# A split attention kernel: fourteen maxima of the second unit before the first scores, the last unit of the full attentions in two halves

## The edit

Fourteen maxima of the second unit (AHEAD) are placed before the first score pair, in all four attentions; after the first four of them (EARLY) comes the step that turns and sends the first unit's rows. In the three full attentions the last unit is replaced by two units of 256 queries. A halved unit has 32 maxima and 16 slots; one of its score pairs holds all four heads at 256 queries, made by four products of 256 columns, and its exponential is still 128 by 1024. Its copy, turning and division cover its 256 queries.

```diff
+    LEAD, EARLY, AHEAD = 9, 4, 14
 
     def __init__(self, causal):
         self.causal = causal
-        self.units = [(g, NC - 1 - k if g % 2 else k) for g in range(NG) for k in range(NC)]
...
+        if not causal:
+            g, k, _, _ = self.units.pop()
+            self.units += [(g, k, 0, TPC // 2), (g, k, TPC // 2, TPC)]
...
-        steps = [(u, pp, qt, kc, par) for pp in range(2) for qt in range(TPC) for kc in chunks for par in (1, 0)]
+        steps = [(u, pp, qt, kc, par) for pp in range(2) for qt in range(qa, qb) for kc in chunks for par in (1, 0)]
...
+    def halved(self, u):
+        return self.units[u][3] - self.units[u][2] < TPC
+
+    def ticks(self, u):
+        return self.keys(self.units[u][1]) * (1 if self.halved(u) else 2)
...
+        halved = self.halved(u)
+        if halved and not half:
+            return
         self.steps.append(("values", u, j, first, last, half))
+        if half:
+            self.value_of += [self.n_values] * (2 if halved else 4)
+            self.n_values += 1
...
         for step in self.maxima(0):
             self.run(step)
+        starts = [0]
+        for u in range(len(units)):
+            starts.append(starts[-1] + self.ticks(u))
+        pending, reached, total, clock = self.maxima(1), 1, 0, 0
+        queued = [(starts[1] - self.LEAD, len(pending))]
+        for n in range(min(self.AHEAD, len(pending) - 1)):
+            if n == self.EARLY:
+                self.tick(True)
+            self.run(pending.pop(0))
+            total += 1
         self.tick(True)
-        starts = [0]
-        for _, k in units:
-            starts.append(starts[-1] + 2 * self.keys(k))
-        pending, reached, queued, total, clock = [], 0, [], 0, 0
         waiting = []
-        for u, (g, k) in enumerate(units):
+        for u, (g, k, qa, qb) in enumerate(units):
             n_keys = self.keys(k)
             for j in range(n_keys):
                 first = self.tiles
-                for pp in range(2):
+                for pp in range(2)[self.halved(u):]:
...
+                    for half in range(2) if self.halved(u) else (pp,):
+                        if waiting:
+                            self.values(*waiting[0], half)
...
+                for part in range(2) if plan.halved(u) else ():
+                    for par in range(2):
+                        ins = e.matmul(c.bank((t + par) % 4)[:, part * CH // 2:(part + 1) * CH // 2],
+                                       KT[half(par), j // TPC, 2 * g + part, j % TPC * P:(j % TPC + 1) * P],
+                                       QR[half(par), q, 2 * g + part, qa * P:qb * P], start=True, stop=True)
+                for par in () if plan.halved(u) else range(2):
...
+                for hh in range(GH if plan.halved(u) else 0):
+                    rhs = self.PB[:, (first + hh % 2) % self.PBS, hh // 2 * CH // 2:(hh // 2 + 1) * CH // 2]
+                    ins = e.matmul(c.bank(4)[32 * hh:32 * hh + VW, qa * P:qb * P], c.VA[:, j, GH * g + hh, :], rhs,
+                                   start=j == 0, stop=last, tile_position=(0, 32 * hh), skip_group_check=True)
...
+                for hh in range(GH if a < b and not plan.halved(u) else 0):
...
-                for q in range(TPC):
+                for q in range(*plan.units[u][2:]):
...
-                e.activation(c.EV[:, u % 2, :], c.bank(4), ACT.Copy).then_inc(self.copied.sem, 1)
+                e.activation(c.EV[:, u % 2, qa * P:qb * P], c.bank(4)[:, qa * P:qb * P], ACT.Copy).then_inc(self.copied.sem, 1)
...
+                here = bank[:, qa * P:qb * P].rearrange("p (q h w) -> p q h w", h=GH, w=32)
+                inverse = c.rd[:, qa * GH:qb * GH].rearrange("p (q h) -> p q h", h=GH)
+                e.reciprocal(inverse, here[:, :, :, HD]).then_inc(self.inverse.sem, 1)
```

More of the change, by code:

```diff
@@ L1570 @@
 class HeadsPlan:
-    LEAD = 9
+    LEAD, EARLY, AHEAD = 9, 4, 14
     def __init__(self, causal):
         self.causal = causal
-        self.units = [(g, NC - 1 - k if g % 2 else k) for g in range(NG) for k in range(NC)]
+        self.units = [(g, NC - 1 - k if g % 2 else k, 0, TPC) for g in range(NG) for k in range(NC)]
+        if not causal:
+            g, k, _, _ = self.units.pop()
+            self.units += [(g, k, 0, TPC // 2), (g, k, TPC // 2, TPC)]
         self.steps, self.slots, self.tiles, self.exps = [], 0, 0, 0
         self.later = []
-        self.exp_of, self.tile_off, self.turned = [], [], []
-        self.rows_slot, self.out_slot, self.last_max, self.last_tile = {}, {}, {}, {}
+        self.exp_of, self.tile_off, self.turned, self.value_of = [], [], [], []
+        self.n_values = 0
+        self.rows_slot, self.out_slot, self.last_max, self.last_value = {}, {}, {}, {}
         self.lay_out()
@@ L1591, in maxima @@
     def maxima(self, u):
-        g, k = self.units[u]
+        g, k, qa, qb = self.units[u]
         chunks = range(k + 1 if self.causal else NC)
-        steps = [(u, pp, qt, kc, par) for pp in range(2) for qt in range(TPC) for kc in chunks for par in (1, 0)]
+        steps = [(u, pp, qt, kc, par) for pp in range(2) for qt in range(qa, qb) for kc in chunks for par in (1, 0)]
         if u == 0:
@@ L1633, in values @@
     def values(self, u, j, first, last, half):
+        halved = self.halved(u)
+        if halved and not half:
+            return
         self.steps.append(("values", u, j, first, last, half))
+        if half:
+            self.value_of += [self.n_values] * (2 if halved else 4)
+            self.n_values += 1
         if last and half:
-            self.last_tile[u] = first + 3
+            self.last_value[u] = self.n_values - 1
             self.steps.append(("empty", u))
@@ L1667, in lay_out @@
                     self.tick()
-                    if waiting:
-                        self.values(*waiting[0], pp)
+                    for half in range(2) if self.halved(u) else (pp,):
+                        if waiting:
+                            self.values(*waiting[0], half)
                 waiting = [(u, j, first, j == n_keys - 1)]
@@ L1706, in __init__ @@
         self.split = sig.claim("maxima_split", 5 * n)
-        self.m_out = [sig.dma(f"maxima_out{k}", n // 2) for k in range(2)]
-        self.m_in = [sig.dma(f"maxima_rows{k}", n) for k in range(2)]
+        self.m_out = [sig.dma(f"maxima_out{k}", (n + 1 - k) // 2) for k in range(2)]
+        self.m_in = [sig.dma(f"maxima_rows{k}", (n + 1 - k) // 2 * 2) for k in range(2)]
         self.scored = sig.claim("scores_made", p.tiles // 2)
         self.exped = sig.claim("scores_exped", p.exps)
-        self.valued = sig.claim("values_added", p.tiles // 4)
+        self.valued = sig.claim("values_added", p.n_values)
         self.copied = sig.claim("context_copied", n)
@@ L1750, in sync @@
                 _, u, slot = step
-                g, q = self.plan.units[u]
-                k = u % 2
+                g, q, qa, qb = self.plan.units[u]
+                k, span = u % 2, slice(qa * P, qb * P)
                 e.wait_ge(*self.emptied(slot))
@@ L1760, in sync @@
                     first = par * HALF + TERMS
-                    e.dma_start(QR[first:first + SPLIT * SLOTS:SLOTS, q, 2 * g:2 * g + 2, :],
-                                rows[par]).then_inc(self.m_in[k].sem, 16)
+                    e.dma_start(QR[first:first + SPLIT * SLOTS:SLOTS, q, 2 * g:2 * g + 2, span],
+                                rows[par][:, :, span]).then_inc(self.m_in[k].sem, 16)
     def slot_bank(self, slot):
@@ L1781, in tensor @@
                 _, u, pp, qt, kc, par, slot = step
-                g, q = plan.units[u]
+                g, q, qa, qb = plan.units[u]
                 for chunk in range(n_chunks, max(q, kc) + 1):
@@ L1797, in tensor @@
                 _, u, j, pp, t = step
-                g, q = plan.units[u]
+                g, q, qa, qb = plan.units[u]
                 off = plan.tile_off[t]
                 diag = self.causal and j >= TPC * q
-                if j == 0 and pp == 0:
+                if j == 0 and (pp == 0 or plan.halved(u)):
                     e.wait_ge(*self.m_in[u % 2][u + 1 - (u % 2)])
@@ L1804, in tensor @@
                     e.wait_ge(*self.exped[plan.exp_of[t - 4]])
-                for par in range(2):
+                for part in range(2) if plan.halved(u) else ():
[4 more added lines that the diff above has]
+                for par in () if plan.halved(u) else range(2):
                     ins = e.matmul(c.bank((t + par) % 4)[:, off:CH], KT[half(par), j // TPC, 2 * g + pp, j % TPC * P:(j % TPC + 1) * P],
@@ L1814, in tensor @@
                 _, u, j, first, last, part = step
-                g, q = plan.units[u]
+                g, q, qa, qb = plan.units[u]
                 a, b = max(plan.tile_off[first], part * CH // 2), (part + 1) * CH // 2
-                e.wait_ge(*self.exped[plan.exp_of[first + 3]])
-                if j == 0 and part == 0:
+                e.wait_ge(*self.exped[plan.exp_of[first + (1 if plan.halved(u) else 3)]])
```

(20 more changed lines are left out.)

## What the kernel has to compute

```python
scores = jnp.einsum('bhqd,bhkd->bhqk', q, k) / np.float32(np.sqrt(hd))
...
aw = jax.nn.softmax(scores, axis=-1)
out = jnp.einsum('bhqk,bhkd->bhqd', aw, v)
```

## Baseline

| | |
|---|---|
| time, median of 3 runs | 4019.3 us (4014.93 to 4042.92) |
| profiled execution, its own time | 4016.81 us |
| its span | 4014.9 us |
| TensorE busy | 3552.6 us (88%) |
| VectorE busy | 3083.7 us (77%) |
| ScalarE busy | 2272.8 us (57%) |
| maxima by tensor_reduce (L1887) | 3456, busy 2100.1 us |
| exponentials (L1846) | 1856, busy 1852.2 us |
| chain that ended last | VectorE 51%, TensorE 40%, ScalarE 4% |

### Its profile

The page is one execution under the profiler, slowest core; times in us unless marked ns, Lnnn a source line. Parts: engine busy times, 40 slices in busy tenths (PEclk is TensorE's granted clock), DMA queues, the critical chain, the costliest instruction groups (busy, mean ns, idle before and its releaser), DMA issues.

```text
span 4014.9 us, 71724 instructions
## 1 busy us (share of the span) xinstructions
PE 3552.6 (88%) x29020; PEld 1436.6 (36%) x29020; DVE 3083.7 (77%) x6696; ACT 2272.8 (57%) x2630; POOL 139.3 (3%) x373
## 2 busy tenths in 40 slices
PE   5989889779999996799999988499997899999886
PEld 3756756522222223122222254222223122222362
DVE  5255535689999964899999656797985999999547
ACT  2222232228888882288888822158574388888721
POOL 0000000110000000000000000200000000000000
PEclk8889889869999998699999989689998799999988
DMA  0010520130000001300000000400002200000000
GB/s 29 2 51 1 115 43 1 27 95 2 2 2 2 2 2 50 95 2 2 2 2 2 2 22 0 116 2 2 2 2 55 62 2 2 2 2 2 23 1 11
DMA packets 32731, 84.55 MB, mean 21 GB/s; under 512 B 10096, under 2 KB 25232, under 8 KB 26000
## 3 DMA queue, kind: packets, MB, share of 16 engines
q1 hardware_dynamic: 32256, 78.17, 7.2%
q10 hardware_dynamic: 144, 1.79, 0.1%
HBM read 65.24 MB, written 14.70 MB: 20 GB/s over the span
## 4 chain that ended last, share of the span: by engine, by line
DVE 51%; PE 40%; ACT 4%; issue 2%; DMA 2%; SPq 1%; POOL 0%; ACTq 0%; DVEq 0%; POOLq 0%
DVE pm L1887 42%; PE ps L1821 7%; PE ps L1788 4%; PE ps L949 3%; PE ps L952 3%; PE ps L2111 3%; PE ps L2087 3%; PE ps L1028 3%; PE ps L1806 3%; ACT arena L1846 2%; PE ps L1477 1%; PE ps L1212 1%; PE ps L748 1%; DVE XN L293 1%; DVE stat L283 1%
## 5 line engine op out<-in xcount | busy, mean ns | idle before, releaser
L1887 DVE TENSOR_REDUCE pm<-ps 128x1 f32<-128x512 f32 x3456 | 2100.1, 681 | 72.3 <-PE ps L1788 67.4
L1846 ACT ACTIVATE arena<-ps 128x1024 f32<-128x1024 f32 (+3 forms) x1856 | 1852.2, 1002 | 481.0 <-PE ps L1806 342.7
L1788 PE MATMUL ps<-arena 64*128 64x512 bf16 (+2 forms) x3712 | 1297.3, 398 | 36.9 <-DVE pm L1887 20.5
L1821 PE MATMUL ps<-arena,VA 128*16 128x256 f32 (+1 forms) x14592 | 1141.3, 385 | 44.0 <-ACT EV L1866 25.5
L1806 PE MATMUL ps<-arena 64*128 64x512 bf16 (+1 forms) x3712 | 1054.2, 380 | 22.5 <-DMA arena<-m_dram 21.1
L1788 PEld LDWEIGHTS ps<-arena 64*128 64x128 bf16 x3712 | 331.1, 93 | 1106.8 <-DVE pm L1887 892.3
L1821 PEld LDWEIGHTS ps<-arena,VA 128*16 128x16 f32 x14592 | 240.8, 94 | 533.2 <-ACT arena L1846 421.4
L1806 PEld LDWEIGHTS ps<-arena 64*128 64x128 bf16 x3712 | 196.1, 94 | 121.1 <-issue 83.4
L968 ACT ACTIVATE EV<-ps 128x512 f32<-128x512 f32 x128 | 76.3, 598 | 203.6 <-PE ps L949 203.6
L980 DVE TENSOR_TENSOR arena<-EV,ps 128x512 f32<-128x512 f32 x128 | 87.9, 687 | 125.5 <-PE ps L952 120.9
L949 PE MATMUL ps<-XNT,arena 128*128 128x512 f32 x304 | 161.3, 613 | 2.3 <-DVE arena L1255 1.5
(11 more groups left out here) (272 smaller groups left out, 2674.8 us busy)
## 6 DMA issues: line engine op xcount, KB each, us to landing
arena<-parts_dram SPq DMA_DIRECT2D x192, 128.0 KB, 2.9
parts_dram<-parts SPq DMA_DIRECT2D x32, 384.0 KB, 2.9
arena<-k_dram SPq DMA_DIRECT2D x20, 528.0 KB, 10.9
arena<-in_pad SPq DMA_DIRECT2D x16, 512.0 KB, 8.1
parts<-k_dram SPq DMA_DIRECT2D x8, 528.0 KB, 6.3
arena<-in_w SPq DMA_DIRECT2D x4, 1024.0 KB, 6.4
early<-in_late SPq DMA_DIRECT2D x1, 2184.5 KB, 8.3
VA<-k_dram SPq DMA_DIRECT2D x4, 528.0 KB, 7.0
```

The costliest lines, as they stand in the source:

```text
L1788: ins = e.matmul(bank[:, 0:w], QR[half(par), q, 2 * g + pp, qt * P:(qt + 1) * P], KT[half(par), kc, 2 * g + pp, 0:w], start=True, stop=True)
L1821: ins = e.matmul(c.bank(4)[32 * hh:32 * hh + VW, a:b], c.VA[:, j, GH * g + hh, :], self.PB[:, (first + hh) % self.PBS, a:b], start=j == 0 ...
L1846: e.activation(self.PB[:, s:s + 2, offs[0]:CH], c.bank(t % 4, 2).rearrange("p (a t) -> p a t", a=2)[:, :, offs[0]:CH], ACT.Exp, scale=self ...
L1887: e.tensor_reduce(top, bank, AX, ALU.max).then_inc(self.emptied_v.sem, 1)
```

## A guess before measuring

VectorE's maxima were taken to pace full attentions, ScalarE's exponentials their last 41 slots. 8 us for each of three full attentions, 24 us, plus about 3 us in the causal one made 27 us: 3992 us, between 3981 and 4006.

## Measured

Run time went down by 0.7%.

The changed kernel took 3996.07 us (median of 5 runs, 3991.63 to 3996.87) against 4019.3 us before (median of 5 runs, 4014.93 to 4042.92). The ratio is 0.993, with a 95% interval of 0.9912 to 0.9948: 23 us, or 0.6%, faster, and clear of noise.

A forecast was written before the change was run, and what follows sets the result against it.

The forecast's parts named there:

- early maxima in the idle time of the first row transfer: Start of each full attention: fourteen second-unit maxima fill VectorE waits of 2.5 and 4.5 us.
- the halved unit: End of each full attention: halving the last unit spreads its maxima over more slots; 2.2 us gained per attention.
- the causal attention: Causal attention start: row store waits behind gather issues, so seven more maxima fit before the scores; about 3 us gained.
- lighter slots: Full attention start: 14 slots fall from 1.79 to 1.23 us, 0.56 us each, 7.8 us gained.
- a later first score: Full attention start: the first score comes about 2 us later, behind ten maxima in TensorE's order.
- slots that fall from 1.23 to 1.03 us: Full attention end: 16 slots drop from VectorE's pace to that of ScalarE's exponentials; 3.2 us gained.
- the additional unit change and the smaller products: Full attention end: one more unit change and smaller score products give back about 2 us.
- the shorter copy, turning and division: Full attention end: the halved last unit's shorter output gains 1 us.
- strongest case for a slower kernel: Halved slots: four 256-query score products add 0.8 us each, 77 us in all, near 4070 us; slower by over 1%: 0.03.

The follow-up runs named there:

- maxima in pairs near the end: Changed kernel, but slots planned with one maximum each near the end of full attentions alternate two and none; 3991.16 us, ratio 0.9925 against the kernel before.

## Review

### Why the prediction came out right, and which of its steps did not

**The sum.** 27 us were forecast, 3992 us; measured were 23 us, 3996.07 us. The mechanism of the largest part, early maxima in the idle time of the first row transfer, was right. That the total came so near is in part luck: this part was sized 0.9 us per attention too low, and two smaller terms too high, the halved unit by 1.8 us per attention and the causal attention by 2.7 us as this pair of traces reads it.

**The main cause.** In each full attention, VectorE, which sets the pace of all middle units with 64 maxima of 0.60 us, sat idle for 2.47 and 4.52 us while the first unit's negated maxima went through GpSimd, TensorE, ScalarE and DRAM. Fourteen maxima of the second unit now run in that time. In the 22 us from the step that joins the first unit's maxima VectorE was busy 13.75 us before and 20.91 us with the early maxima alone; that kernel took 3995.02 us against 4022.0 in the same series, 27 us less, no smaller a gain than the 23 us of the whole change. When the same fourteen maxima stood before the start of the transfer instead of inside it, only 10 us were gained (4012.06 against 4022.0).

**Early maxima, forecast 5.8 us per full attention** (7.8 from lighter slots, less 2 for a later first score). With them alone a full attention was 6.7 us shorter. Lighter slots are slots, each from one score pair to the next, that carry two maxima instead of three. They were right; the delay of the first score was mis-sized. The first score product came 6.8 us after the joining step's start before (873.94 less 867.12) and 7.7 us after it in the changed kernel (873.81 less 866.16): 0.8 us later, not 2. The first exponential came 1.2 us later (47.1 us after the first maximum against 45.9). Four of the fourteen maxima stand ahead of the row step and run while it is prepared, and the other ten overlap the whole DMA round trip.

**Halved last unit, forecast 2.2 us per full attention** (3.2 from slots that fall from 1.23 to 1.03 us, less 2, plus 1). Alone it gave 4023.43 against 4022.0 us, no difference. From the end of the 13th unit a full attention took 111.4 us with the halved unit and 111.8 without it, so it is worth 0.4 us. The forecast did see that the plan would spread two maxima in 16 slots to one in 32. The step that failed is the price of such a slot: 1.03 us was taken from slots without any maximum. A slot with one maximum lasts 1.09 us, because values, scores and one unpaired maximum take TensorE 1.09 us. And the 1.23 us on the other side of the account held the unit's output, which is not saved; 64 maxima alone are 38.2 us, 1.19 us a slot. So, as an estimate from these prices, 16 slots of 1.19 and 16 of 1.03, 35.5 us, became 32 of 1.09, 34.9 us: 0.6 us instead of 3.2.

The traces check this account. In the first full attention the 13th unit's first exponential, the last exponential and the end of the last division stand at 1358.81, 1507.97 and 1512.16 us before, and at 1350.49, 1500.21 and 1503.42 us after. The slots thus took 149.2 and 149.7 us, 0.6 us more where the prices alone say 0.6 less. The other 1.2 us are left for the additional unit change and the smaller products, forecast at 2. The end behind the last exponential fell from 4.2 to 3.2 us, the 1 us that was forecast for the shorter copy, turning and division. The forecast's strongest case for a slower kernel, in which four score products of 256 columns stretch every halved slot by 0.8 us, did not occur: where those slots hold no maximum they run at ScalarE's 1.03 us.

**Causal attention, forecast 3 us.** The trace pair shows 0.3 us, but the forecast mechanism worked: from the first to the second exponential it was 10.0 us before and 6.2 us after, 3.8 us less, because seven more of the second unit's maxima now stand ahead of the first scores. These two exponentials, before and after:

```profile
2612.06 1.02 ACT L1846 ACTIVATE arena<-ps 128x1024 f32<-128x1024 f32 x1 [15.88 <-PE ps L1810]
2622.07 1.02 ACT L1846 ACTIVATE arena<-ps 128x1024 f32<-128x1024 f32 x1 [8.99 <-PE ps L1810]
```

```profile
2597.28 1.02 ACT L1879 ACTIVATE arena<-ps 128x1024 f32<-128x1024 f32 x1 [15.74 <-PE ps L1839]
2603.45 1.02 ACT L1879 ACTIVATE arena<-ps 128x1024 f32<-128x1024 f32 x1 [5.14 <-PE ps L1839]
```

The first unit ended 4.0 us earlier. Nearly all of it was given back in one later unit, the eighth. Its window in the kernel before and in the changed one, TensorE alone (start and end, us, busy us and instructions, clock, DMA share, GB/s):

```profile
2828.70:2846.20 17.50, 15.78 (x116) 0.86 0.01 3
```

```profile
2810.30:2831.35 21.05, 20.36 (x116) 0.50 0.01 2
```

The same 116 instructions took 3.6 us longer, at a granted clock of 0.50 (1.2 GHz) instead of 0.86 (most of the window at 2.4 GHz). The change does not touch the plan of this unit. With the halved unit alone, without any early maximum, the same unit took 21.10 us at 0.50 and the whole causal attention 471.6 us; with all of the change it took 467.5 us. Between these two traces of like clock the early maxima give 4.1 us. In five of six profiled executions the unit ran at 0.50; the trace before was the exception. So the forecast's 3 us was right in kind and, by this pair, 1.1 us too low; 0.3 us is what the other pair of traces happens to show. Why the clock stays low in this unit in most executions was not tested.

### What to carry to other kernels

When one engine sets the pace of a long pipeline, look for its idle time where the pipeline fills, and put work of a later unit inside that wait, behind the step that starts the transfer and not before it. A shorter tail need not make the kernel shorter (here 17 us less of it gave 0.4 us): price each new kind of slot (here one maximum, values and scores) on every engine before trusting the shorter tail, since a mixed slot may be bound by a third engine. Compare stages of a kernel only between traces whose granted clock agrees there.

### What the runs showed of the hardware

- A single 64-row product of 512 columns and a pair of them in the two row halves both held TensorE's chain for 0.22 us at full clock, so that the order of small products alone moved a full attention by 1.5 us (111.4 to 109.9 us from the end of the 13th unit to the end).
- In the same chain the score pair behind the products with the values takes 0.32 us and the pair of maxima behind the scores 0.22 us, for the same shapes. The place decides and not the kind: in the kernel before, where a maximum comes first behind the values, it takes 0.32 us and the score pair behind it 0.22 us (at 1390.66 and 1390.98 us). The Trainium skill ("TensorEngine Tiling (Array Packing)", key properties) says that changing the tiling mode drains TensorE. The values are tiled by columns and the scores by rows, and the 0.10 us agree with it; no run here separates it from other causes.
- In the first 22 us after the joining step of the first full attention the granted clock averaged 0.60 both without and with the early maxima, though TensorE was busy 15.55 us (85 products) without and 21.16 us (106 products) with them: more work for TensorE did not bring the full clock sooner. With the rows sent after all fourteen maxima it averaged 0.53, with TensorE busy 17.62 us (64 products). Why it rose later there was not tested.
- The causal attention, with one and the same plan of steps, took 467.5, 462.2 and 468.0 us in the three profiled kernels that send the rows after four early maxima (the changed one, the early maxima alone, and maxima in pairs near the end). In the windows from its start to the end of its seventh unit the clock was 0.88, 0.92 and 0.88.
